# A pre-norm layer with chunked delta-rule attention and eight experts: one group of sequences inverted ahead of the slots instead of two, the second solved on GpSimd, attention one group ahead, the router in its group's own slot

## The edit

Ahead of the slots only the pair (0, 0) is inverted on TensorE; the blocks of (0, 1) are solved on GpSimd like those of later pairs, and its back is done in slot 0. In each slot the back is that of the next pair and the front that of the one after it, so fronts run one slot later than in the kernel before and slot 6 has a back too. The router's first stages (0 to 10) follow the back in the slot before, the others (11 to 26) are in the group's own slot, and the biased sum of stage 26 is added between the gathers of experts 1 and 2. O is computed ahead of S. GpSimd no longer splits W2 and reduces no maximum across partitions; VectorE does the split with the scale applied in the same instruction, so that ScalarE's second pass over W2 goes, and TensorE spreads the maximum. Half of W1 and six eighths of W2 are converted inside slot 0. Some tiles get storage of their own instead of lying in the landed weights, others are shared by the two groups. Of the long lists of ScalarE's work ahead of the slots and of VectorE's `between` only the new side is shown.

```diff
-        hp = [w1f[:, E // 2 * i:E // 2 * (i + 1), :].rearrange("p e f -> p (e f)").bitcast(F16).rearrange(
-            "p (a c t) -> p a c t", a=2, c=FB) for i in range(2)]
-
-
-        spare = lambda lo, n: w2words[:, lo:lo + n]
-        Zb = spare(1024, W * W).rearrange("p (j i) -> p j i", j=W)
-        Yb = spare(2048, COLS * W).rearrange("p (c i) -> p c i", c=COLS)
-        Yt = spare(2176, COLS * W).rearrange("p (c i) -> p c i", c=COLS)
-        unit = spare(2304, COLS * W).rearrange("p (c i) -> p c i", c=COLS)
-        XTD = [spare(2560 + 512 * h, 512).rearrange("p (t c) -> p t c", t=TILES) for h in range(H)]
+        hp = [w1f[:, 0:E // 2, :].rearrange("p e f -> p (e f)").bitcast(F16).rearrange("p (a c t) -> p a c t", a=2, c=FB),
+              sb("hp1", [P, 2, FB, TILES * P], F16)]
...
-        USUAL = {**{s: (s,) for s in range(5)}, 6: (5,), 7: (6,), 9: (7,), **{s + 2: (s,) for s in range(8, 22)}, 27: (22,), 29: (24,), 31: (26,)}
-        FIRST_ROUTER = ((7, 8), (9, 10, 11), (12, 13), (14, 15), (16, 17), (18, 19, 20, 21), (22, 23, 24, 25, 26))
-        LATER = {7: (0,), 8: (1, 2), 9: (3, 4), 11: (5,), 12: (6,), 13: (7,), **{s + 6: (s,) for s in range(8, 25)}, 31: (26,)}
-
-
-        AHEAD = dict(ws=8, q=9, x0=12, t5=14, xc5=15, t6=17, xc6=18, vn=20, so=21)
-        FIRST = dict(ws=6, q=7, x0=26, t5=27, xc5=28, t6=29, xc6=30, vn=31, so=31)
-        LATE_W2 = {0: 4, 1: 5, 2: 6, 3: 7}
-        SECOND_AT = 9
+        PREP_AT = {19: (0,), 20: (1,), 21: (2,), 22: (3,), 23: (4,), 24: (5,), 26: (6,), 27: (7,), 28: (8,), 29: (9,), 30: (10,)}
+        PREP_FIRST = {22: (0,), 23: (1,), 24: (2,), 25: (3,), 26: (4,), 27: (5,), 29: (6,), 30: (7,), 31: (8, 9, 10)}
+
+
+        BIASES = {12: (22,), 14: (24,), 16: (26,)}
+        ROUTER_AT = {0: (11, 12), 1: (13,), 2: (14,), 3: (15,), 5: (16,), 6: (17,), 7: (18, 19), 8: (20, 21), **BIASES}
+        ROUTER_FIRST = {0: (7, 8), 1: (9, 10, 11), 2: (12, 13), 3: (14, 15), 4: (16, 17), 5: (18, 19), 6: (20, 21), **BIASES}
+
+
+        FRONT = dict(keys=0, gq=2, d=3, v=4)
+        FRONT_FIRST = dict(keys=6, gq=8, d=9, v=10)
+        BACK = dict(ws=6, q=7, x0=8, t5=10, xc5=11, t6=13, xc6=14, vn=16, so=17, x1=18)
+        BACK_FIRST = dict(ws=None, q=None, x0=12, t5=14, xc5=15, t6=17, xc6=18, vn=20, so=21, x1=22)
+
+
+        LATE_W1 = {9: 4, 13: 5, 17: 6, 21: 7}
+        LATE_W2 = {3: 2, 7: 3, 11: 4, 15: 5, 19: 6, 23: 7}
...
+            lay_out(0, 1)
...
+            order = [(n, h) for n in range(N) for h in range(H)]
+            for ready, group in zip(order, order[3:]):
+                lay_out(*group)
+                store(*ready)
+                bring_back(*group)
...
-            first_level(0, 1)
-            pool.wait_ge(scale_ready, 1)
-            pool.partition_all_reduce(wmax[:, 4:8], wmax[:, 0:4], P, RMAX).then_inc(scale_ready, 1)
-
-            KEYS_AFTER = 3
-            for e in range(E):
-                pool.wait_ge(w2_hi, 2 * e + 2)
-                pool.tensor_tensor(w2p[:, 1, e, :, :], w2f[:, e, :, :], w2p[:, 0, e, :, :], ALU.subtract).then_inc(w2_lo, 1)
-                if e == KEYS_AFTER:
-                    pool.wait_ge(rkT_sb, N * H)
-                    pool.wait_ge(ld_ready, 6)
-                    keys(1, 0)
-            keys(1, 1)
...
+            solve(0, 1)
+            pool.wait_ge(rkT_sb, N * H)
+            pool.wait_ge(ld_ready, 6)
+            keys(1, 0)
+            keys(1, 1)
             solve(1, 0)
-            keys(2, 0)
-            solve(1, 1)
-            order = [(n, h) for n in range(1, N) for h in range(H)]
-            for back, front in zip(order[1:], order[2:]):
+            order = [(n, h) for n in range(N) for h in range(H)]
+            for back, front in zip(order[2:], order[3:]):
...
+                act.wait_ge(att[1 - h]["based"], n + 1 if h else n)
                 scaled(Qs, bk[0], "dexp", n, h).then_inc(att[h]["Qs"], 1)
...
                 act.activation(w2p[:, 0, e, :, :], w2f[:, e, :, :], ACT.Copy, scale=wmax[:, 5:6]).then_inc(w2_hi, 1)
-                act.activation(w2f[:, e, :, :], w2f[:, e, :, :], ACT.Copy, scale=wmax[:, 5:6]).then_inc(w2_hi, 1)
...
+                    if before is None and u == 0:
+                        decays_exp(1)
+                    if before is None and u in LATE_W1:
+                        high_1(LATE_W1[u])
                     if before is None and u in LATE_W2:
                         high_2(LATE_W2[u])
...
+            att_keys(0, 0, ATT_FIRST[0])
+            pieces(0, 1)
             att_dec(0, 0, ATT_FIRST[0])
+            att_v(0, 0, ATT_FIRST[0])
+            att_keys(0, 1, ATT_FIRST[1])
             att_dec(0, 1, ATT_FIRST[1])
             att_x0(0, 0, ATT_FIRST[0])
             att_v(0, 1, ATT_FIRST[1])
+            pieces(2)
+            att_xt(0, 0, ATT_FIRST[0], 1)
+            pieces(3, 4)
+            att_xt(0, 0, ATT_FIRST[0], 2)
+            pieces(5)
+            act.wait_ge(rk_made, H)
             keep_rkT(1, 0)
+            pieces(6)
+            keep_rkT(1, 1)
+            att_xt(0, 0, ATT_FIRST[0], 3)
+            pieces(7)
+            keep_rkT(2, 0)
+            keep_rkT(2, 1)
+            att_xt(0, 0, ATT_FIRST[0], 4)
+            for i in range(TILES):
+                base(0, 0, i)
+            keep_rkT(3, 0)
+            att_xt(0, 0, ATT_FIRST[0], 5)
+            act.wait_ge(scale_ready, 3)
+            high_1(0)
+            high_2(0)
+            keep_rkT(3, 1)
+            high_1(1)
             att_vnew(0, 0, ATT_FIRST[0])
+            high_1(2)
+            high_1(3)
+            gates_exp(1)
             prep_at(5, 0, 0)
+            high_2(1)
             act.nop().then_inc(m["hhi"], 2)
+            act.wait_ge(w1_lo, E // 2)
             act.wait_ge(w2_lo, 2)
+            act.wait_ge(small_scaled, 2)
...
+            def split_low_2(e):
+
+                dve.wait_ge(w2_hi, e + 1)
+                dve.scalar_tensor_tensor(w2p[:, 1, e, :, :], w2f[:, e, :, :], wmax[:, 5:6], w2p[:, 0, e, :, :], ALU.mult,
+                                         ALU.subtract).then_inc(w2_lo, 1)
...
-                if u == min(at["so"] + 1, UNITS - 1):
+                if u == at["x1"]:
+                    att_x1(n, h, ATT, first=at["ws"] is None)
                     att_s(n, h, ATT)
-                    att_x1(n, h, ATT)
...
                 if u == 26:
                     prior()
+                    dve.wait_ge(m["acc"], 2 + done(n, h, E, 1))
                     dve.wait_ge(m["b2_ps"], done(n, h))
...
                     if e == 0:
+                        dve.wait_ge(m["link"], n * (H * LINKS) + (h * LINKS + cnt[0]))
+                    elif e == 2:
...
+                if (k, part) == (1, 0):
+                    moments(1)
+                if (k, part) == (1, 1):
+                    norms(1, 0)
                 if (k, part) == (2, 0):
+                    norms(1, 1, 2)
+                if (k, part) == (2, 1):
+                    read_keys(1, 0)
+                if (k, part) == (3, 0):
+                    read_keys(1, 1)
+                if (k, part) == (3, 1):
+                    read_keys(2, 0)
+                if (k, part) == (4, 0):
+                    read_keys(2, 1)
+                if (k, part) == (4, 1):
                     weight_bounds()
+                    lengths(1)
+                if (k, part) == (5, 0):
+                    read_keys(3, 0)
+                    weight_tops()
+                if (k, part) == (5, 1):
                     weight_scales()
+                if (k, part) == (6, 0):
+                    read_keys(3, 1)
...
             for k in range(1, LEVELS):
                 att_tn(0, 0, ATT_FIRST[0], k)
-                if k == 1:
-                    norms(1)
-                att_tn(0, 1, ATT_FIRST[1], k)
                 between(k, 0)
-                for h in range(H):
-                    att_x(0, h, ATT_FIRST[h], k)
+                att_x(0, 0, ATT_FIRST[0], k)
                 between(k, 1)
-            att_s(0, 0, ATT_FIRST[0])
-            decays_out(1)
-            split_low(7)
+            weight_small()
+            split_low(0)
+            gates_in(1)
             att_x1(0, 0, ATT_FIRST[0], first=True)
             for u in range(5):
                 prep_at(u, 0, 0)
-            att_s(0, 1, ATT_FIRST[1])
-            att_x1(0, 1, ATT_FIRST[1], first=True)
+            log_decay_parts(1)
             prep_at(6, 0, 0)
+            for e in range(1, E // 2):
+                split_low(e)
+            split_low_2(0)
+            split_low_2(1)
+            att_s(0, 0, ATT_FIRST[0])
             dve.nop().then_inc(m["hlo"], 2)
             dve.nop().then_inc(m["acc"], 2)
-            slot((0, 0), (0, 1), (1, 0), (1, 0), None, (1, 1))
+            slot((0, 0), (0, 1), (1, 0), None)
...
+                    ins = pe.matmul(tl(bk[2])[:, i, :], intraT[h][:, i, :], vnew[h][:, i, :], start=True, stop=True)
+                ins.then_inc(a["O_ps"], 1)
+                for i in range(TILES):
```

(194 more changed lines are left out.)

267 lines of the change are left out of this document (95 added, 172 removed).

## What the kernel has to compute

```python
x = x + attn(layernorm(x));  x = x + ffn(layernorm(x))
# attn, in chunks of C = 64 positions, one head of 128
rk = x / max(norm(x), 1e-12);  wk = rk shifted by one position
v = x @ W_write.T;  beta = sigmoid(x @ W_beta.T)
log_decay = -exp(A_log) * softplus(x @ W_alpha.T + dt_bias)
cum = cumsum(log_decay);  L = tril(exp(cum_i - cum_j))
M = tril(-(wk*beta) @ wk.T * L, -1);  A = inverse(I - M)
intra = tril(rk @ wk.T * L, -1)
for each chunk:                      # S is carried from chunk to chunk
    v_new = A @ (v*beta) - A @ (wk*beta*exp(cum)) @ S
    o = (rk*exp(cum)) @ S + intra @ v_new
    S = exp(cum_last) * S + (wk*exp(cum_last - cum)).T @ v_new
out = x + o @ W_read.T
# ffn: all 8 experts on every token, weighted by a top-p gate
gate = probs * keep(top_p = 0.8),  probs = softmax(x @ Wr + br)
y = sum_e gate_e * (relu(x @ W1_e + b1_e) @ W2_e + b2_e)        # hidden size 512
```

## Baseline

| | |
|---|---|
| time, median of 3 runs | 574.4 us (573.73 to 575.27) |
| the profiled execution's own time | 570.41 us |
| its span | 568.7 us |
| PE, DVE, ACT, POOL busy | 90%, 76%, 76%, 38% of the span |
| mean granted clock of TensorE | 0.988 |
| first expert product | at 92.54 us |

### Profiler output for the unedited kernel

One profiled execution on the slowest core, in us unless ns is written; L12 is line 12 of the kernel. 1 busy time (PEld: TensorE's weight loads), 2 busy tenths in 40 slices (PEclk: granted clock), 3 DMA queues, 4 the chain that ended last, 5 costly groups with the idle time before them and its releaser, 6 DMA issues.

```text
span 568.7 us, 14399 instructions
## 1 busy us (share of the span) xinstructions
PE 511.1 (90%) x5164; PEld 397.1 (70%) x5164; DVE 434.2 (76%) x1206; ACT 429.8 (76%) x783; POOL 217.2 (38%) x462
## 2 busy tenths in 40 slices
PE   2869967589699999999989999999999999999996
PEld 1759966366477777677767787777767776666775
DVE  5787886777848787788868787878687768876775
ACT  2465684868667868887779868976897688898994
POOL 6210042668758368618840787068500000000000
PEclk9989999899999999999999999999999999999999
DMA  7900000010010110020001000110000000000000
GB/s 190 266 0 2 1 0 1 10 39 2 14 39 2 21 52 1 12 61 3 2 14 45 19 2 12 27 37 2 12 2 20 2 2 1 21 2 1 20 2 20
DMA packets 23771, 13.91 MB, mean 24 GB/s; under 512 B 8424, under 2 KB 21904, under 8 KB 23696
## 3 DMA queue, kind: packets, MB, share of 16 engines
q1 hardware_dynamic: 23344, 12.80, 8.6%
q10 hardware_dynamic: 352, 0.15, 0.1%
HBM read 10.06 MB, written 2.89 MB: 23 GB/s over the span
## 4 chain that ended last, share of the span: by engine, by line
PE 40%; DVE 9%; issue 5%; ACT 4%; DVEq 0%; ACTq 0%
PE bank L1402 17%; PE bank L1415 15%; DVE w1f L1063 3%; ACT w1f L619 2%; ACT w2f L615 2%; DVE x_all L1041 1%; PE bank L1280 1%; PE bank L1392 1%; PE bank L1318 1%; PE bank L1300 1%; PE bank L1248 1%; PE bank L1310 1%; PE bank L1302 1%; DVE rk L964 1%; PE bank L1321 1%
## 5 line engine op out<-in xcount | busy, mean ns | idle before, releaser
L1063 DVE TENSOR_TENSOR w1f<-w2f,w1f 128x512 f16<-128x512 f32 x256 | 183.9, 718 | 81.5 <-ACT w1f L619 79.6
L1402 PEld LDWEIGHTS bank<-w2p,w1f 128*128 128x128 f16 x3072 | 190.5, 98 | 77.3 <-DVE w1f L1063 10.7
L615 ACT ACTIVATE w2f<-bank,b1s 128x512 f32<-128x512 f32 x256 | 177.2, 692 | 62.0 <-PE bank L1415 56.1
L1402 PE MATMUL bank<-w2p,w1f 128*128 128x128 f16 x3072 | 213.4, 220 | 10.2 <-DVE x_all L1041 9.8
L1415 PE MATMUL bank<-xp,w1p 128*128 128x512 f16 x768 | 209.0, 381 | 6.2 <-ACT w1f L619 3.1
L619 ACT ACTIVATE w1f<-bank,b1s 128x512 f16<-128x512 f32 x256 | 176.3, 689 | 0.6 <-PE bank L1402 0.6
L1415 PEld LDWEIGHTS bank<-xp,w1p 128*128 128x128 f16 x768 | 67.1, 98 | 41.5 <-ACT w1f L619 4.3
L440 POOL TENSOR_TENSOR w2f<-w2f 128x128 f32<-128x128 f32 (+30 forms) x186 | 82.1, 441 | 28.2 <-DMA w2f<-lt_blocks 14.1
L1041 DVE SCALAR_TENSOR_TENSOR x_all<-bank,gates,x_all 128x128 f32<-128x128 f32 (+1 forms) x256 | 86.8, 341 | 4.0 <-issue 2.1
L442 POOL TENSOR_TENSOR w2f<-w2f 128x128 f32<-128x128 f32 (+30 forms) x186 | 75.2, 404 | 14.6
L388 POOL TENSOR_TENSOR x_all<-Qs,x_all 128x512 f32<-128x512 f32 x6 | 7.7, 1279 | 94.9 <-ACT Qs L519 94.9
(11 more groups left out here) (206 smaller groups left out, 569.4 us busy)
## 6 DMA issues: line engine op xcount, KB each, us to landing
w2f<-lt_blocks SPq DMA_DIRECT2D x6, 512.0 KB, 4.5
x_all<-in_L_attn_out_dram SPq DMA_DIRECT2D x4, 512.0 KB, 7.1
w1f<-in_L_ffn_W_dram SPq DMA_DIRECT2D x1, 2048.0 KB, 11.0
w2f<-in_L_ffn_W_dram SPq DMA_DIRECT2D x8, 256.0 KB, 6.5
out_dram<-x_all SPq DMA_DIRECT2D x8, 256.0 KB, 2.3
lt_blocks<-LT SPq DMA_DIRECT2D x24, 16.0 KB, 1.8
x_blocks<-w2f SPq DMA_DIRECT2D x6, 64.0 KB, 1.5
w2f<-x_blocks SPq DMA_DIRECT2D x24, 16.0 KB, 1.7
```

The lines of the kernel that those rows point to most:

```text
L615: act.activation(hf[u % 2], bank[UP[u % 2]][:, :], ACT.Relu, bias=b1s[:, e, c:c + 1], scale=H_SCALE).then_inc(m["hf"], 1)
L1063: dve.tensor_tensor(hp[e % 2][:, 1, c, :], hf[u % 2], hp[e % 2][:, 0, c, :], ALU.subtract).then_inc(m["hlo"], 1)
L1402: ins = pe.matmul(tl(DOWN[e % 2])[:, i, :], hp[e % 2][:, a, c, i * P:(i + 1) * P], w2p[:, w, e, c, :], start=(c == 0 and j == 0), stop=(c ...
```

## Expected

Slots were taken as bound by TensorE with ScalarE, the 92.5 us ahead by a chain of waits through successive inversions. Terms of -15, -15.5 and +8.5 gave -22, taken as -18: 556 us, range 546 to 569.

## On the chip

Slower: a run takes 2.4% more time than it did.

The changed kernel takes 589.56 us (median of 4 runs, 588.48 to 589.97) against 574.84 us: a ratio of 1.0239, interval 1.0208 to 1.0270. It is slower, and the forecast was faster. The profiled executions took 589.2 and 570.41 us, so their spans (587.5 and 568.7) lie 18.8 us apart where the medians lie 14.7 apart.

A forecast was written before the change was run, and what follows sets the result against it.

The forecast's parts named there:

- the slots start 15 us earlier: Ahead of the slots: with one group's inversion off TensorE, the slots start near 77.5 us instead of 92.54.
- inversion of 30 us: Ahead of the slots: six levels of one group's inversion at 5 us each, 30 us instead of 43.
- The 12.9 us from the inverse to the first expert product: Ahead of the slots: 14.9 us before, less about 2 for O ahead of S and one group fewer.
- 15.5 us less in the first two slots: Slots 0 and 1: 125 us together instead of 140.5, with attention one group ahead and slot 0 less crowded.
- the extra back in one slot at 8.5 us: One more slot carries attention's second half: 8.5 us longer, from slot 5's 55 us against 46.5 in the last two.
- the sum: Whole kernel: -15 - 15.5 + 8.5 = -22 us, taken as -18 because something would be in the way.
- GpSimd's solve has room in a slot: In the slots: GpSimd can fit its solve within a slot; no time was added for it.
- The way named to a slower kernel: Router's last stages before the gather stall TensorE 3.5 us in seven slots: 24.5 us back, 581 us; slower overall: 0.08.

## Review

### Why the prediction was wrong

The main cause of the slower kernel is where GpSimd's preparation of the next keys falls. The change put the router's normalisation late into the slot before its own, behind the attention's back, in units 19 to 23. GpSimd's solve ends just then, and the keys that follow it, a copy and three products of 3.64 us together, meet the four VectorE instructions that finish the normalisation: these take 3.77 us instead of 1.12, TensorE waits 4.43 us for them, and its clock runs at half for some microseconds after. It happens in four slots. With the keys moved ahead of the solve, and nothing else, the kernel took 576.43 us, the same as the kernel before (ratio 1.0015 instead of 1.0239): that one order is worth 2.2 points of the 2.4 that were lost.

The second cause is the distance of the router's steps. The change has its transposes one unit behind the last step of the normalisation, where the kernel before had two, and the logits one behind the split of their input. TensorE waits 2.03 and 0.7 us there even without GpSimd. Put one unit later, the steps gave 0.9 points alone and 1.4 on top of the moved keys. With both, the kernel took 567.19 us, 1.2% faster than before. So the idea behind the change has a gain of 7.7 us, less than forecast, and the two placements together cost 22.4, nearly three times that.

Point by point:

- The prediction had the slots start 15 us earlier; it was 9.6. Its inversion of 30 us measured 32.0 and began 0.7 later. The 12.9 us from the inverse to the first expert product became 15.6: I named the weight splits before that product and gave them no price, and GpSimd's first keys made them 4.34 us instead of 2.06. Holding those keys back freed the splits, but the keys then fell on the first units' work, and in the profiled execution nearly all of it was lost again. The 32.0 us are not fixed either: TensorE's granted clock was 0.50 for some 9 of them, and where it was 1.00 from 36 us on, in an execution of a kernel that differs only later, the inversion took 28.0.
- It had 15.5 us less in the first two slots, for work less crowded; it was 7.5, and 11.5 with keys and steps moved. The step was sound and the size near: slot 0 alone fell from 81.1 to 67.2 us, and slot 1, the first with the collision, grew from 60.8 to 67.2.
- It priced the extra back in one slot at 8.5 us, by a slot that had a back alone. Slots 5 to 7 grew by 15 us (slot 5 by 4, slots 6 and 7 by 11), and by 12 with keys and steps moved; the front that slot 5 now has as well was left out of the sum.
- "GpSimd's solve has room in a slot" is the step that failed. The room was there, and the solve was never late: in the slots TensorE, VectorE and ScalarE show no wait for GpSimd or for a transfer. But I asked only whether GpSimd would be done in time, and not what VectorE would be doing when GpSimd came to the keys. So the sum had nothing for slots 2 to 4, which grew from 177 to 198 us; with keys and steps moved they take 185.
- The way named to a slower kernel, router stages just before the gather stalling TensorE by 3.5 us in seven slots, gave 581 us. That it came within 9 us of the 589.56 is luck, since the place was another: TensorE's waits for the gather are 7.7 us in all, 9.8 before. It was the first stages, in the slot before, and not the last ones.

Left open: why the best of these kernels stays 11 us above the forecast. By the profiles slots 5 to 7 are 12 us longer in it than before and slots 2 to 4 are 8 us longer; but the two profiled executions differ by only 0.7 us where the medians differ by 7.7, so the profiles make it look some 7 us too long, in places not known. A wait at the product down of 17.6 us (9.8 before) goes with it, and no run took that wait away. Ahead of the slots that kernel still has the wait of 4.11 us for the weight splits, and TensorE's granted clock is 0.50 from 82 to 96 us, by estimate at most 7 us of lost clock (half of the 14); no run held the first keys back in it. Nor was it tried to put the keys at a moment that meets no VectorE work.

### What to carry to other kernels

When work moves between slots, lay VectorE's and GpSimd's schedules side by side and look at what meets, not only at whether each engine has room: a collision of 2.65 us in a chain that TensorE waits for cost about 3.6 us a slot. Keep the distance in units between a producer and TensorE's use that the old schedule had, unless a trace shows that it was slack. A wait taken away from one place is worth what is left at the next place that waits; here holding the first keys cut one wait from 4.1 to 1.8 us, and another of 3.9 us came up ten microseconds on. And before comparing profiles of two kernels, compare executions of one: the same inversion took 28 or 32 us here.

### What was not expected of the hardware

VectorE and GpSimd took turns by whole instructions: four VectorE instructions, 1.12 us without GpSimd, needed 3.77 us beside a GpSimd copy of 0.61 and products of 1.01 us, each ending 0.08 us behind one of these. Weight splits with two inputs in SBUF suffered too (4.34 against 2.06 us for three), while VectorE's gather instructions, which have one of their two inputs in PSUM, kept their 0.34 to 0.35 us beside the same products in the kernel with the keys moved ahead of the solve. The half clock after a wait of 4.43 us cost about 2 us a slot, nearly as much as the 2.4 us that the collision had added to the wait: with the wait filled by needless products, at a granted clock of 1.00, four slots were 8.3 us shorter in all, though VectorE's four instructions still took 3.77 us in three of them and 2.16 in one.
